# Routed experts of a small language model on one core: page pairs in the first product, bias and relu page by page, expert numbers loaded without a range check

**Profile.** One profiled execution on the slowest core, in us unless ns is written; L12 is line 12 of the kernel. 1 busy time (PEld: TensorE's weight loads), 2 busy tenths in 40 slices (PEclk: granted clock), 3 DMA queues, 4 the chain that ended last, 5 costly groups with the idle time before them and its releaser, 6 DMA issues. The chain is left out here.

```text
span 793.1 us, 12067 instructions
## 1 busy us (share of the span) xinstructions
PE 499.1 (63%) x4134; PEld 362.1 (46%) x4135; DVE 489.7 (62%) x1515; ACT 230.4 (29%) x394; POOL 245.9 (31%) x335
## 2 busy tenths in 40 slices
PE   0698599100089374073008999846677666999997
PEld 0366477100067251062007998323444343677676
DVE  5687533599949797931025555135888873567666
ACT  0221132760033111010002343023345444544441
POOL 1121221485500000677724442466654100000000
PEclk9999999655579555555558999876688998999999
DMA  4143000000000620000013554101110000000000
GB/s 166 34 119 139 1 1 1 0 0 0 0 1 2 129 87 0 19 26 26 25 27 79 121 113 95 22 19 23 21 20 17 2 2 1 1 14 7 7 14 14
DMA packets 58122, 27.69 MB, mean 35 GB/s; under 512 B 48298, under 2 KB 55178, under 8 KB 57293
## 3 DMA queue, kind: packets, MB, share of 16 engines
q1 hardware_dynamic: 37070, 18.53, 8.8%
q10 hardware_dynamic: 16896, 4.20, 2.4%
q0 software_dynamic: 4096, 4.20, 2.1%
HBM read 15.37 MB, written 11.54 MB: 34 GB/s over the span
## 5 line engine op out<-in xcount | busy, mean ns | idle before, releaser
L1314 POOL DMA_INDIRECT slot_x<-xn,slot_u x64 | 63.9, 998 | 41.1 <-DVE before L1264 21.9
L1732 POOL DMA_INDIRECT yg<-slot_y,slot_u x64 | 61.7, 964 | 29.9 <-issue 18.2
L2126 PE MATMUL banks<-w,hid 128*128 128x64 f32 x512 | 63.9, 278 | 0.0
L2126 PEld LDWEIGHTS banks<-w,hid 128*128 128x128 f32 x512 | 59.6, 191 | 7.2 <-issue 7.2
L2014 DVE TENSOR_TENSOR parts<-banks,share 128x512 f32<-128x512 f32 x32 | 34.3, 1073 | 35.1 <-PE banks L2126 35.1
L1035 PE MATMUL banks<-ident,qk_rows 128*128 128x128 f32 x32 | 6.1, 323 | 74.5 <-PEq L764 74.5
L2186 ACT ACTIVATE hid<-banks,b 128x512 f32<-128x512 f32 x64 | 40.4, 684 | 35.9 <-PE banks L2117 35.9
L1555 POOL COPY w1e<-w 65x128 f32 x128 | 32.9, 305 | 52.6 <-PE banks L1450 39.2
L1441 PE MATMUL banks<-ident,xs 128*64 128x128 f32 x128 | 17.9, 285 | 48.3 <-DVE xsT L1541 48.3
L1477 ACT ACTIVATE xsT<-banks 64x512 f32<-64x512 f32 x32 | 17.4, 585 | 86.6 <-PE banks L1441 86.6
L1523 DVE COPY w2e<-w 128x64 f32 x128 | 20.4, 219 | 33.4 <-PE banks L1461 29.8
(11 more groups left out here) (370 smaller groups left out, 1247.9 us busy)
## 6 DMA issues: line engine op xcount, KB each, us to landing
slot_x<-zeros SPq DMA_DIRECT2D x4, 1024.0 KB, 7.0
xs<-slot_x SPq DMA_DIRECT2D x32, 128.0 KB, 2.4
slot_y<-ys ACTq DMA_DIRECT2D x32, 128.0 KB, 1.9
x_bc<-in_x SPq DMA_DIRECT2D x1, 2048.0 KB
w<-in_w SPq DMA_DIRECT2D x1, 2048.0 KB
idx_bc<-idx_scratch SPq DMA_DIRECT2D x1, 1024.0 KB, 4.7
slot_x<-xn,slot_u POOLq DMA_INDIRECT x64, 2.1
yg<-slot_y,slot_u POOLq DMA_INDIRECT x64
```

Of the source, the lines that this page charges most:

```text
L1314: nc.gpsimd.indirect_dma_start(A["slot_x"], bass.IndirectOffsetOnAxis(ap=S.slot_u[:, c, b:b + 1], axis=0), S.xn[:, b, :], None).then_inc(s ...
L1732: nc.gpsimd.indirect_dma_start(yg[:, j, b, :], None, A["slot_y"], bass.IndirectOffsetOnAxis(ap=S.slot_u[:, j, b:b + 1], axis=0)).then_inc( ...
L2126: last = M(y_bank(k)[:, D * e:D * e + D], hid[:, r, e, T * k:T * k + T], S.w2_1[:, e, :], start=False, stop=(e == E1 - 1))
```

**Old kernel.**

| what | before |
|---|---|
| time, median of 3 runs | 794.41 us (794.31 to 794.79) |
| the profiled execution, its own time | 794.87 us |
| its span | 793.1 us |
| stretch 425 to 450 us: PE, PEld busy | 24.66, 24.25 of 25 us |
| the same stretch: DVE, ACT, POOL busy | 13.09, 10.10, 9.80 us |
| the same stretch: granted clock of PE, DMA share | 1.00, 0.53 |
| L1450 first products, x256 | PE 33.8 us |
| L1461 second products, x256 | PE 31.0 us |
| L1441 turning of rows, x128 | PE 17.9 us |
| L1529 relu, x32, mean 678 ns | DVE 20.7 us |
| L1523 copies of second weights, x128, mean 219 ns | DVE 20.4 us |
| L1555 copies of first weights, x128, mean 305 ns | POOL 32.9 us |

**Computes.**

```python
def _L0_ffn_ref(x, Wr, br, W1, b1, W2, b2):       # x normalised, W1 (64, 64, 128), W2 (64, 128, 64)
    xf = x.reshape(-1, D)
    logits = xf @ Wr + br
    topk_logits, topk_idx = jax.lax.top_k(logits, TOP_K)          # TOP_K = 2
    gates = jax.nn.softmax(topk_logits, axis=1)
    combine = jnp.zeros((T, E)).at[jnp.arange(T)[:, None], topk_idx].add(gates)
    out = jnp.zeros((T, W2.shape[-1]))
    for e in range(E):
        h = jax.nn.relu(xf @ W1[e] + b1[e])
        y = h @ W2[e] + b2[e]
        out = out + combine[:, e:e + 1] * y
```

**Patch.** Two pages of 64 columns each are turned by one transpose, so that one page lies in rows 0 to 63 and the other in rows 64 to 127. The first products of such a pair use 64 rows each and write to two PSUM banks; the table of first weights is loaded twice, once for each half. The bias is turned once into a column for each expert and added in DVE, in the same instruction as the relu, now one for each page with the bias column at the page's owner. The registers for the owners are loaded without a range check. The zeroing of the padded rows at the stage's start is gone.

```diff
-            sp.dma_start(S.w1_0[0:D, :, :], A["w1_0"].rearrange("e d h -> d e h")).then_inc(S.experts_in, 16)
-            sp.dma_start(S.w1_0[D:D + 1, :, :].rearrange("p e h -> p (e h)"), A["b1_0"].rearrange("(o e) h -> o (e h)", o=1)
-                         ).then_inc(S.experts_in, 16)
+            for half in (0, D):
+                sp.dma_start(S.w1_0[half:half + D, :, :], A["w1_0"].rearrange("e d h -> d e h")).then_inc(S.experts_in, 16)
+            sp.dma_start(S.b1_0[:, :], A["b1_0"]).then_inc(S.experts_in, 16)
...
         owners = lambda eng, g, n: nc.values_load_multi_w_load_instructions(
-            S.owner_row[0:1, bass.ds(g * CH, n)], engines=(eng.engine,), min_val=0, max_val=E0 - 1)[1]
+            S.owner_row[0:1, bass.ds(g * CH, n)], engines=(eng.engine,), min_val=0, max_val=E0 - 1,
+            skip_runtime_bounds_check_because="the owners are clamped to the last expert on chip, and count upwards from zero")[1]
...
-                    for k in range(CH):
-                        last = nc.tensor.transpose(S.ps[r][0:D, T * k:T * k + T], xs[:, r, k, :], S.ident[:, :])
+                    for j in range(NP2):
+                        last = nc.tensor.transpose(S.ps[r][:, T * j:T * j + T],
+                                                   xs[:, r, 2 * j:2 * j + 2, :].rearrange("p a d -> p (a d)"), S.ident[:, :])
...
-                        last = M(S.ps[2 + r][:, T * k:T * k + T], w1e[:, r, k, :], xsT[:, r, T * k:T * k + T],
-                                 start=True, stop=True)
+                    for j in range(NP2):
+                        for a in range(2):
+                            rows = slice(D * a, D * a + D)
+                            last = M(up_bank(r, a)[:, T * j:T * j + T], w1e[rows, r, j, :], xsT[rows, r, j, :],
+                                     start=True, stop=True)
...
+            pe.wait_ge(S.experts_in, 80)
+            nc.tensor.transpose(S.ps[7][:, 0:E0], S.b1_0[:, :], S.ident[0:E0, 0:E0]).then_inc(b1_turned, 1)
...
-                    V.tensor_scalar(hidT[:, r, :, :].rearrange("p k t -> p (k t)"), S.ps[2 + r][:, :], 0.0, None,
-                                    ALU.max).then_inc(relued, 1)
+                    for k in range(CH):
+                        j, a = k // 2, k % 2
+                        V.tensor_scalar(hidT[:, r, k, :], up_bank(r, a)[:, T * j:T * j + T], b1T[:, bass.ds(experts[r * CH + k], 1)],
+                                        0.0, ALU.add, ALU.max).then_inc(relued, 1)
...
-            V.memset(w1e[D:128, :, :, :], 0.0).then_inc(padded, 1)
-            V.memset(xsT[D:128, :, :], 0.0).then_inc(padded, 1)
-            dve.wait_ge(padded, 2)
-            V.memset(xsT[D:D + 1, :, :], 1.0).then_inc(padded, 1)
             split_b2(dve)
-            dve.wait_ge(S.experts_in, 64)
+            dve.wait_ge(b1_turned, 1)
+            V.tensor_copy(b1T[:, :], S.ps[7][:, 0:E0]).then_inc(b1_copied, 1)
+            dve.wait_ge(b1_copied, 1)
...
-                    nc.gpsimd.tensor_copy(w1e[0:D + 1, r, k, :], S.w1_0[:, bass.ds(experts[r * CH + k], 1), :].rearrange("p a h -> p (a h)")
+                    rows = slice(D * (k % 2), D * (k % 2) + D)
+                    nc.gpsimd.tensor_copy(w1e[rows, r, k // 2, :], S.w1_0[rows, bass.ds(experts[r * CH + k], 1), :].rearrange("p a h -> p (a h)")
                                           ).then_inc(w1_copied, 1)
```

More of the change, by code:

```diff
@@ L1353, in _ @@
             sl.after(pe, "owner row")
-            pe.wait_ge(S.experts_in, 64)
+            pe.wait_ge(S.experts_in, 80)
             for i in range(0, NCH // 2):
@@ L1389, in experts_stage @@
     NG = S.slots // W
+    NP2 = CH // 2
     with ExitStack() as ctx:
@@ L1393, in experts_stage @@
         xs = sb("xs", [128, 2, CH, D])
-        xsT = sb("xsT", [128, 2, W])
-        w1e = sb("w1e", [128, 2, CH, HID])
+        xsT = sb("xsT", [128, 2, NP2, 128])
+        w1e = sb("w1e", [128, 2, NP2, HID])
+        b1T = sb("b1T", [HID, E0])
         w2e = sb("w2e", [HID, 2, CH, D])
@@ L1404, in experts_stage @@
         turned = sem("slots_turned")
-        padded = sem("padded")
+        b1_turned = sem("b1_turned")
+        b1_copied = sem("b1_copied")
         xsT_copied = sem("xsT_copied")
@@ L1417, in experts_stage @@
         owners = lambda eng, g, n: nc.values_load_multi_w_load_instructions(
-            S.owner_row[0:1, bass.ds(g * CH, n)], engines=(eng.engine,), min_val=0, max_val=E0 - 1)[1]
+            S.owner_row[0:1, bass.ds(g * CH, n)], engines=(eng.engine,), min_val=0, max_val=E0 - 1,
+            skip_runtime_bounds_check_because="the owners are clamped to the last expert on chip, and count upwards from zero")[1]
+        up_bank = lambda r, a: S.ps[2 + 2 * r + a]
         block = ctx.enter_context(nc.Block())
@@ L1446, in turn @@
                     pe.wait_ge(xsT_copied, i * 2 + r + 1)
-                    for k in range(CH):
-                        if k == 0:
-                            pe.wait_ge(w1_copied, (i * 2 + r) * CH + CH)
-                        last = M(S.ps[2 + r][:, T * k:T * k + T], w1e[:, r, k, :], xsT[:, r, T * k:T * k + T],
-                                 start=True, stop=True)
+                    pe.wait_ge(w1_copied, (i * 2 + r) * CH + CH)
+                    for j in range(NP2):
[3 more added lines that the diff above has]
+                                     start=True, stop=True)
                     last.then_inc(h_ready, 1)
@@ L1455, in turn @@
                 for r in range(2):
-                    pe.wait_ge(relued, i * 2 + r + 1)
+                    pe.wait_ge(relued, (i * 2 + r) * CH + CH)
                     pe.wait_ge(w2_copied, (i * 2 + r) * CH + CH)
                     pe.wait_ge(y_copied, i * 2 + r + 1)
+                    if i == 0 and r == 1:
+                        pe.wait_ge(b1_copied, 1)
                     for k in range(CH):
-                        last = M(S.ps[4 + r][:, D * k:D * k + D], hidT[:, r, k, :], w2e[:, r, k, :], start=True, stop=True)
+                        last = M(S.ps[6 + r][:, D * k:D * k + D], hidT[:, r, k, :], w2e[:, r, k, :], start=True, stop=True)
                     last.then_inc(y_ready, 1)
-            pe.wait_ge(padded, 3)
+            pe.wait_ge(S.experts_in, 80)
+            nc.tensor.transpose(S.ps[7][:, 0:E0], S.b1_0[:, :], S.ident[0:E0, 0:E0]).then_inc(b1_turned, 1)
             turn_rows(0)
@@ L1476, in copy_rows @@
                     act.wait_ge(turned, i * 2 + r + 1)
-                    N(xsT[0:D, r, :], S.ps[r][0:D, :], ACT.Copy).then_inc(xsT_copied, 1)
+                    N(xsT[:, r, :, :].rearrange("p j t -> p (j t)"), S.ps[r][:, 0:NP2 * T], ACT.Copy).then_inc(xsT_copied, 1)
             def turn(i, more):
@@ L1485, in turn @@
                     act.wait_ge(stored[r], i * 16 + 16)
-                    N(ys[:, r, :, :], S.ps[4 + r][:, 0:CH * D].rearrange("p (k d) -> p k d", d=D), ACT.Copy).then_inc(y_copied, 1)
+                    N(ys[:, r, :, :], S.ps[6 + r][:, 0:CH * D].rearrange("p (k d) -> p k d", d=D), ACT.Copy).then_inc(y_copied, 1)
                     act.wait_ge(y_copied, i * 2 + r + 3)
@@ L1524, in copy_w2, with turn @@
                                   ).then_inc(w2_copied, 1)
-            def turn(i, more):
+            def turn(i, experts):
                 for r in range(2):
                     dve.wait_ge(h_ready, i * 2 + r + 1)
-                    V.tensor_scalar(hidT[:, r, :, :].rearrange("p k t -> p (k t)"), S.ps[2 + r][:, :], 0.0, None,
-                                    ALU.max).then_inc(relued, 1)
-                if more:
+                    for k in range(CH):
+                        j, a = k // 2, k % 2
+                        V.tensor_scalar(hidT[:, r, k, :], up_bank(r, a)[:, T * j:T * j + T], b1T[:, bass.ds(experts[r * CH + k], 1)],
+                                        0.0, ALU.add, ALU.max).then_inc(relued, 1)
+            split_b2(dve)
+            dve.wait_ge(b1_turned, 1)
+            V.tensor_copy(b1T[:, :], S.ps[7][:, 0:E0]).then_inc(b1_copied, 1)
+            dve.wait_ge(b1_copied, 1)
+            experts = owners(dve, 0, 2 * CH)
+            for r in range(2):
+                copy_w2(experts, r)
+            for i in range(0, NG // 2):
+                turn(i, experts)
+                if i + 1 < NG // 2:
                     experts = owners(dve, i * 2 + 2, 2 * CH)
@@ L1536, in turn @@
                         copy_w2(experts, r)
-            V.memset(w1e[D:128, :, :, :], 0.0).then_inc(padded, 1)
-            V.memset(xsT[D:128, :, :], 0.0).then_inc(padded, 1)
-            dve.wait_ge(padded, 2)
-            V.memset(xsT[D:D + 1, :, :], 1.0).then_inc(padded, 1)
-            split_b2(dve)
-            dve.wait_ge(S.experts_in, 64)
[L1544 to L1549, removed]
         @block.gpsimd
@@ L1554, in copy_w1 @@
                 for k in range(CH):
-                    nc.gpsimd.tensor_copy(w1e[0:D + 1, r, k, :], S.w1_0[:, bass.ds(experts[r * CH + k], 1), :].rearrange("p a h -> p (a h)")
```

(8 more changed lines are left out.)

**Outcome.** The edit saved 1.0% of the run time.

The changed kernel took 785.29 us (median of four runs, 784.89 to 787.63) beside 794.36 us for the kernel before: a ratio of 0.9895 with a 95% interval of 0.9872 to 0.9918, so 9.1 us faster. The profiled execution took 784.89 us, its span was 782.9 us.

What follows compares the result with a forecast made beforehand. Two engines, DVE and TensorE, fill a turn; after the change DVE is the limit at 4.0 us against 4.44. About 7 us from 16 turns plus 3.5 us at the start make about 10.5 us: 784 us, range 775 to 791.

Steps and rivals of the forecast that it cites:

- The idle 1.97 us of DVE in each turn: Experts stage, DVE between relu and second-weight copies: mostly eight owner loads with range checks; without checks 0.9 us.
- The rival in which the load itself costs the time: DVE's gap is the load, not its checks: 5.1 us a turn, kernel near 801 us; chance of slower 0.09.
- TensorE was called as full as DVE: Experts stage turn: first products 1.87 us, turning 0.88 us, second products about as long as the first.
- Row halves: TensorE in the experts stage: first products 1.87 to about 0.9 us, turning to about 0.5, turn some 3.3 us.
- DVE was to be the limit: Experts stage turn: relu by page 1.9 us instead of 1.27, gap 0.9, copies 1.2; 4.0 us against 4.44.
- 16 turns at 0.45 us: Experts stage: each of 16 turns shortens by 0.45 us, about 7 us in all.
- The start was to give 3.5 us: Start of the experts stage: three zeroings go, about 3 us; shorter owner loads make it 3.5 us.
- The second copy of the first weights: Second load of the first-weight table: should arrive long before the experts stage needs it.

**Why the prediction was right in the total, and wrong in two of its terms.**

The 9.1 us have two causes, both in the experts stage, which is 8.9 us shorter in the trace. The larger part, 5.3 us, lies ahead of its first relu: behind the first load of pages DVE begins 3.4 us earlier without the zeroings, its first owner load takes 1.03 us instead of 3.30, and 0.4 us goes back, mostly to the copy of the bias columns and slightly longer copies of second weights. With the unchecked loads alone in the kernel before, that stretch was 2.3 us shorter, so this share is measured by a run; the share of the zeroings is read from the two traces, and no run took them out alone.

The other 4.0 us are turns (a turn works on two groups of four pages; there are 16), and there the cause is that two engines filled a turn and the change relieves both. With the unchecked loads alone in the kernel before the time was 0.9969 of before, about 2.5 us, and turns stayed at 4.52 us, because TensorE's weight loads had no gap. With everything else of the change but checked loads the kernel took 807.94 us, 1.0147 of before, because DVE then adds 2.16 us of relu by page to gaps of 1.6 to 2.4 us for the checked loads, and TensorE, kept waiting, was granted less clock (0.50 until 440 us, then 0.67 and 0.80 in two stretches of 20 us, where the changed kernel had 1.00). Only both together bring the turn from 4.56 us, the mean before, to 4.12 us wherever nothing disturbs it.

- *The idle 1.97 us of DVE in each turn were taken as eight owner loads with their checks.* Right that the loads took this time, wrong that the second product could hardly fill it. With the check put back into the changed kernel DVE stood up to 2.39 us with nothing to wait for. But with only the check taken out of the kernel before, DVE waited for TensorE's second products instead, 1.13 and 0.32 us in most turns, so there the loads had mostly hidden a wait. The rival in which the load itself costs the time, near 801 us, is out: unchecked, the first eight owners take 1.03 us in all, in the later turns they show no wait of their own, and the kernel took 785.29 us.
- *TensorE was called as full as DVE.* Right: the unchecked loads alone in the kernel before left turns of 4.44 to 4.58 us in 13 of 15.
- *Row halves were to bring the first products from 1.87 to about 0.9 us and the turning from 0.88 to about 0.5, a TensorE turn of 3.3 us.* Right: 0.97 us and 0.42 us, with 2.00 for the second products, which wait for the relu, 3.4 us. The Trainium skill, page "TensorE: Matmul & The Clock Gate", section "Part 3: Packing small matmuls — row/col tiling", says that small matmuls in different row groups run concurrently and that a weight load for another row group overlaps matmuls in flight; this trace agrees, with sixteen loads of 64 rows in 0.97 us where sixteen of 128 rows took 1.87.
- *DVE was to be the limit, with 1.9 us of relu by page, a gap of 0.9 and 1.2 of copies, 4.0 us in all.* The size is right, 4.12 us, but the gap is another: two waits of 0.28 and 0.43 us for the second products. The turn is a chain, relu of both groups, second product of the second group, copies of its second weights, next relu. The relu was 2.16 us, 0.27 a page against the 0.24 reckoned, with about 0.1 us fixed in each; 0.27 us for 128 columns and 0.635 for 512 put the fixed part, the added bias included, nearer 0.15 (an estimate). A longer relu and a shorter gap cancelled, so that the sum came out near 4.0 us was partly luck. With relus of 512 columns and no bias in the changed kernel the undisturbed turn was 3.50 us, so the page-wise relu gives back 0.6 us of each turn.
- *16 turns at 0.45 us were to give 7 us.* Mis-sized: 4.0 us. The later turns did gain 0.44 us each, 6.7 us over 15 intervals, but the first two took 6.16 and 4.74 us, 2.7 us more than two of 4.12. TensorE had its lower clock until about 424 us in both kernels; before, the first relu came only at 423.57 us, and now two turns begin ahead of 424. With idle matmuls put ahead of the stage in the changed kernel the clock was at 1.00 from 416 us and these turns took 4.10 and 4.41 us.
- *The start was to give 3.5 us.* Mis-sized the other way: 5.3 us. The vanished zeroings gave about the 3 us expected, but the first owner loads fell from 3.30 to 1.03 us, not by the half microsecond reckoned. The two misses nearly cancel, which is luck, and 0.4 us at the stage's end goes against: 5.3 + 4.0 - 0.4 = 8.9 us in place of 10.5.
- *The second copy of the first weights was to be early enough.* Right: the transfers of the tables move 336 GB/s from 285 to 290 us, 51 GB/s in the next 5 us and nothing from 295 to 300 us, over 100 us ahead of the stage. The routing beside them keeps its length, 32.1 us from the last addition of router biases (302.0 us) to the step that sums up the owners (334.1 us) before, 32.0 us after.

**What to carry to other kernels.**

Time in which an engine waits for nothing the profile shows may be register work: look for loads with checks before taking it for slack, and see whether the wait named ended earlier. Where two engines fill a turn, price each half of a change with the other left out; here the unchecked loads alone are worth about 2.5 us, and all the rest of the change without them costs 11 to 12. And a stage that starts earlier after an idle TensorE starts under the lower clock, which gives part of the start back: here about 2.4 us in the first two turns.

**What the runs showed of the hardware.**

- Eight owners loaded with the range check left DVE idle for 3.30 us the first time, and in the changed kernel with the check put back for 1.63 and 2.39 us in two turns in which the profile shows nothing else to wait for. Unchecked the first eight took 1.03 us. In the kernel before, DVE's gap between relu and copies was 1.3 to 2.6 us in a turn, 2.0 on average.
- A slower DVE lowered TensorE's clock with it: with checked loads in the changed kernel, and nothing else altered, the granted clock stayed at 0.50 until 440 us and was 0.67 and 0.80 in the next two stretches of 20 us, where the changed kernel had 1.00 from about 424 us on. The 20 us that it lost by the ratios are therefore more than the checks themselves.
- With relus of 512 columns, at 3.50 us a turn, TensorE waited for loads of the four-page groups six times from 428 to 476 us, 2.8 us in all and 0.99 us at most; in the changed kernel, at 4.12 us, none shows there, and with idle matmuls ahead of the stage, also at 4.12 us, two of 0.21 us at most. The length of the turn alone does not settle it: in the kernel before with unchecked loads, at 4.45 us, such a wait shows in three turns, 0.85 us at most.
